# Group products of attention as passes of rounded halves, with the queries' swap on ACT's queue

**Trace summary.** The page is one execution under the profiler, slowest core; times in us unless marked ns, Lnnn a source line. Parts: engine busy times, 40 slices in busy tenths (PEclk is TensorE's granted clock), DMA queues, the critical chain, the costliest instruction groups (busy, mean ns, idle before and its releaser), DMA issues. The chain is left out here.

```text
span 621.3 us, 15836 instructions
## 1 busy us (share of the span) xinstructions
PE 577.5 (93%) x6073; PEld 347.8 (56%) x6073; DVE 489.3 (79%) x758; ACT 427.9 (69%) x678; POOL 434.4 (70%) x432
## 2 busy tenths in 40 slices
PE   9677999999999999789878799999999999999997
PEld 9334556656656665546545355555555555555554
DVE  4344777776757777867558999999999999999996
ACT  0053666655656566536458898988898898989895
POOL 0005566566565666667617799999999899999996
PEclk9798999999999999988799999999999999999999
DMA  8853334234344221323300100000000000000000
GB/s 197 229 142 89 102 109 128 89 101 129 113 127 122 87 89 61 118 81 124 93 22 5 26 2 14 1 14 1 14 1 15 1 0 14 2 14 1 13 2 13
DMA packets 22328, 38.89 MB, mean 63 GB/s; under 512 B 5132, under 2 KB 14476, under 8 KB 22252
## 3 DMA queue, kind: packets, MB, share of 16 engines
q1 hardware_dynamic: 20848, 34.41, 18.7%
q10 hardware_dynamic: 1404, 3.46, 2.2%
HBM read 23.38 MB, written 1.63 MB: 40 GB/s over the span
## 5 line engine op out<-in xcount | busy, mean ns | idle before, releaser
L1263 POOL TENSOR_TENSOR hidden<-act_out 128x392 f32<-128x392 f32 x256 | 268.0, 1067 | 30.2 <-ACT act_out L1220 20.0
L1220 ACT ACTIVATE act_out<-arena,vec 128x784 f32<-128x784 f32 x256 | 234.4, 943 | 32.8 <-DVE arena L175 26.0
L175 DVE TENSOR_TENSOR arena<-psum,scales 128x784 f32<-128x784 f32 x256 | 241.1, 968 | 8.6 <-PE psum L171 4.5
L1128 PE MATMUL psum<-hidden,arena 128*128 128x392 f32 x384 | 157.3, 493 | 0.4 <-POOL hidden L1263 0.4
L796 POOL TENSOR_TENSOR k_sum<-straight,turned 128x392 f32<-128x392 f32 x32 | 34.2, 1069 | 87.4 <-DMA turned<-crossed 87.4
L169 PE MATMUL psum<-f_halves,w_hi 128*128 128x392 f16 x256 | 84.2, 329 | 2.6 <-PEq L213 2.5
L171 PE MATMUL psum<-f_halves,w_lo 128*128 128x392 f16 x256 | 84.3, 329 | 0.0
L170 PE MATMUL psum<-f_halves,w_hi 128*128 128x392 f16 x256 | 84.2, 329 | 0.0
L1128 PEld LDWEIGHTS psum<-hidden,arena 128*128 128x128 f32 x384 | 68.4, 190 | 14.4 <-POOL hidden L1263 0.8
L836 PE MATMUL psum<-arena 120*128 120x392 f32 x128 | 51.8, 539 | 1.1 <-DMA arena<-in_patches 1.1
L170 PEld LDWEIGHTS psum<-f_halves,w_hi 128*128 128x128 f16 x256 | 25.0, 98 | 47.7 <-issue 43.3
(11 more groups left out here) (145 smaller groups left out, 1193.4 us busy)
## 6 DMA issues: line engine op xcount, KB each, us to landing
turned<-crossed SPq DMA_DIRECT2D x128, 98.0 KB, 2.3
arena<-in_patches SPq DMA_DIRECT2D x30, 367.5 KB, 4.3
arena<-in_w SPq DMA_DIRECT2D x16, 256.0 KB, 3.8
scales<-weight_rows SPq DMA_DIRECT2D x8, 392.0 KB, 4.0
out<-result SPq DMA_DIRECT2D x8, 196.0 KB, 1.9
shifts<-in_shifted_w SPq DMA_DIRECT2D x2, 600.0 KB, 10.4
shifts<-in_shifted_w ACTq DMA_DIRECT2D x2, 600.0 KB, 10.9
qkv_raw<-in_w_qkv ACTq DMA_DIRECT2D x1, 768.0 KB, 23.4
```

The source lines that it names most:

```text
L175: nc.vector.tensor_tensor(to[:, c % DEPTH, :].rearrange("p (i t) -> p i t", i=2), psum[:, c % DEPTH, 0:T].unsqueeze(1).broadcast_to([128, ...
L1128: pe.matmul(to, w2_sb[:, c, :], hidden[:, c % HIDDEN, :], start=(c == 0), stop=False).then_inc(down_done, 1)
L1220: nc.scalar.activation(act_out[:, c % DEPTH, :], scaled[:, c % DEPTH, :], ACT.Gelu, bias=vec[:, V_B1 + c:V_B1 + c + 1]).then_inc(gelu_done, 1)
L1263: nc.gpsimd.tensor_tensor(hidden[:, c % HIDDEN, :], act_out[:, c % DEPTH, 0:T], act_out[:, c % DEPTH, T:2 * T], ALU.add).then_inc(hidden_d ...
```

**Starting point.**

- median of 3 runs: 621.92 us
- profiled execution: time, span: 623.13 us, 621.3 us
- PE, DVE, ACT, POOL busy: 577.5, 489.3, 427.9, 434.4 us
- POOL idle before `k_sum` and `q_sum`, for the DMA `turned<-crossed`: 87.4 and 22.1 us
- DMA `turned<-crossed`, issue to landing: 2.3 us
- mean granted TensorE clock: 0.981

**Task.**

```python
h = tok(x)                                   # shifted patches -> conv -> layernorm -> dense
h = h + attn(layernorm(h))                   # 8 heads of 64, 49 tokens an image
h = h + ffn(layernorm(h))                    # 8 experts, the best two of each token

def tok(x):
    xs = concatenate([x, *shift4(x)], axis=-1)
    y = conv(xs, conv_w, strides=(16, 16)) + conv_b        # y: 64 images x 49 tokens x 128
    y = (y - mean(y)) * rsqrt(var(y) + 0.001) * gamma + beta
    return y @ dense_w + dense_b
def attn(x):
    xn = x / max(norm(x), eps) * 128 ** 0.5 * gamma
    q, k, v = split(xn @ w_qkv)
    q, k = rope(q), rope(k)                  # x*cos + rot*sin, rot swaps neighbours (-x2, x1)
    return softmax(q @ k.T * 64 ** -0.5) @ v @ w_out
def ffn(x):
    top_p, _ = top_k(softmax(x @ Wg), 2);  top_p /= sum(top_p)
    return sum(gelu((x * top_p[i]) @ W1 + b1) @ W2 + b2 for i in 0, 1)   # over all experts
```

**Change tried.** From group 2 on the products of a group are made of float32r halves: ACT rounds the operand into `norm_hi` (or `h_hi`), POOL or DVE subtracts it into `norm_lo` (or `h_lo`), and TensorE adds two passes for means and centring and three for the dense product; centring and the third variance go so in all groups but the last. The router takes float16 halves of the tokens and of its weights, and stands two or three slots later. The norm has one step more (`FIRST`) and begins a slot earlier. DVE makes both sine products ahead of the row maximum and the cosine products; ACT's queue starts the queries' swap; SP issues a slot's loads when both swaps have landed. On TensorE a convolution chunk of odd slots moves between the first variance and `weigh`, and the rest, with `dense`, moves within the slot. Cut to its core (`low_square2`, `low_square3` and their upper halves are like those shown):

```diff
+        ones_r = sb("ones_r", [128, 128], F32R, two)
+        centre_r = sb("centre_r", [128, 128], F32R, two)
+        dense_g_hi = sb("dense_g_hi", [128, D], F32R, two)
+        dense_g_lo = sb("dense_g_lo", [128, D], F32R, two)
+        dense_c_hi = sb("dense_c_hi", [128, D], F32R, two)
+        dense_c_lo = sb("dense_c_lo", [128, D], F32R, two)
+        norm_hi = sb("norm_hi", [128, T], F32R, two)
+        norm_lo = sb("norm_lo", [128, T], F32R, two)
+        h_hi = sb("h_hi", [128, T], F32R, two)
+        h_lo = sb("h_lo", [128, T], F32R, two)
...
-            pe.wait_ge(ffn_x_done, a + 1)
+            pe.wait_ge(f_lo_done, a + 1)
+            if a < LAST - 1:
+                pe.wait_ge(h1_done, a + 2)
+            else:
+                pe.wait_ge(log3_done, a + 1)
             for t in range(4):
-                mm = pe.matmul(psum[0:QT, bank, 8 * t:8 * t + 8], ffn_x[:, a % 2, t:T:4], wg_sb[:, :], start=True, stop=True)
+                to = psum[0:QT, bank, 8 * t:8 * t + 8]
+                pe.matmul(to, f_halves[:, a, 0, t:T:4], wg_hi[:, :], start=True, stop=False)
+                pe.matmul(to, f_halves[:, a, 1, t:T:4], wg_hi[:, :], start=False, stop=False)
+                mm = pe.matmul(to, f_halves[:, a, 0, t:T:4], wg_lo[:, :], start=False, stop=True)
...
+            NORM_AT = [(), (-1, 0, 1, 2, 2), (2, 3, 4, 5, 5)]
+            NORM_AT += [(4 * c - 7, 4 * c - 6, 4 * c - 5, 4 * c - 4, 4 * c - 3) for c in range(3, GROUPS)]
+            CONV_AT = [(), (), (0, 0, 1, 1, 1, 1, 1, 1), (2, 3, 3, 3, 4, 4, 4, 4)]
+            CONV_AT += [(4 * c - 11, 4 * c - 11, 4 * c - 11, 4 * c - 10, 4 * c - 10, 4 * c - 9, 4 * c - 8, 4 * c - 8) for c in range(4, GROUPS)]
+            LOAD_AT = [(), (), (-1, -1, -1, 0), (1, 2, 2, 3), (4, 4, 5, 5)]
+            LOAD_AT += [(4 * c - 14, 4 * c - 13, 4 * c - 12, 4 * c - 11) for c in range(5, GROUPS)]
...
-                def turn(n, side):
-                    sp.wait_ge(crossed_done[side], n + 1)
+                def turn_keys(n):
+                    sp.wait_ge(crossed_done[K], n + 1)
                     for e in range(2):
-                        sp.dma_start(turned[e::2, side, :], crossed[1 - e::2, side, :]).then_inc(turned_in[side], 16)
+                        sp.dma_start(turned[e::2, K, :], crossed[1 - e::2, K, :]).then_inc(turned_in[K], 16)
+
+                def turns_landed(n):
+                    sp.wait_ge(turned_in[K], 32 * n + 32)
+                    sp.wait_ge(turned_in[Q], 32 * n + 32)
...
-                    turn(n, K)
-                    turn(n, Q)
+                    turn_keys(n)
+                    turns_landed(n)
...
+                def turn_queries(n):
+                    act.wait_ge(crossed_done[Q], n + 1)
+                    for e in range(2):
+                        act.dma_start(turned[e::2, Q, :], crossed[1 - e::2, Q, :]).then_inc(turned_in[Q], 16)
...
+                    if g >= WHOLE:
+                        act.wait_ge(y_out, 2 * g + 1)
+                        nc.scalar.activation(norm_hi[:, :], square[:, :], ACT.Copy).then_inc(square_hi_done, 1)
...
+                def high_y_normed(g):
+                    act.wait_ge(y_normed_done, g + 1)
+                    nc.scalar.activation(norm_hi[:, :], y_normed[:, :], ACT.Copy).then_inc(y_normed_hi_done, 1)
...
+                def low_y_normed(g):
+                    dve.wait_ge(y_normed_hi_done, g - WHOLE + 1)
+                    nc.vector.tensor_tensor(norm_lo[:, :], y_normed[:, :], norm_hi[:, :].bitcast(F32), ALU.subtract).then_inc(y_normed_lo_done, 1)
...
+                def low_h(a):
+                    dve.wait_ge(h_hi_done, a + 1)
+                    nc.vector.tensor_tensor(h_lo[:, :], residual[:, tokens(a)], h_hi[:, :].bitcast(F32), ALU.subtract).then_inc(h_lo_done, 1)
...
                     if pair(n):
-                        rope(n, K)
+                        cross(n, K)
+                        cross(n, Q)
                     if pair(n - 1):
                         row_maximum(n - 1)
                     if pair(n):
-                        rope(n, Q)
+                        keep_straight(n, K)
+                        keep_straight(n, Q)
                     if n == 0:
                         low_values(0)
                         low_values(1)
-                    for c in norm_groups(n, EVICT):
+                    for c in norm_groups(n, FIRST):
                         scale1(c)
                     for c in norm_groups(n, DENSE):
-                        floor_variance(c)
+                        if c >= WHOLE:
+                            low_square2(c)
                     for c in norm_groups(n, NORM):
                         scale2(c)
                     if j == 0 and group(a):
                         add_residual(a)
                     if j == 1 and group(a):
+                        low_square3(a)
+                    if j == 1 and group(g - 3):
+                        router_top(dve, g - 3, S)
+                    if j == 2 and group(a):
                         norm_ffn(a)
                     if pair(n - 2):
                         normalise(n - 2)
+                    for c in norm_groups(n, FIRST):
+                        if c >= WHOLE:
+                            low_y_normed(c)
+                    if j == 0 and group(a):
+                        low_h(a)
...
                 def variance1(g):
-                    pe.wait_ge(y_out, 2 * g + 1)
                     if g > 0:
                         pe.wait_ge(floored_done, g)
                     if g > 3:
-                        pe.wait_ge(top_done, g - 3)
-                    pe.matmul(in_s, ones_mean[:, :], square[:, :], start=True, stop=True).then_inc(var1_done, 1)
+                        pe.wait_ge(log3_done, g - 3)
+                    if g < WHOLE:
+                        pe.wait_ge(y_out, 2 * g + 1)
+                        pe.matmul(in_s, ones_mean[:, :], square[:, :], start=True, stop=True).then_inc(var1_done, 1)
+                    else:
+                        pe.wait_ge(square_lo_done, g - WHOLE + 1)
+                        pe.matmul(in_s, ones_r[:, :], norm_hi[:, :], start=True, stop=False)
+                        pe.matmul(in_s, ones_r[:, :], norm_lo[:, :], start=False, stop=True).then_inc(var1_done, 1)
 
                 def dense(g):
-                    pe.wait_ge(y_normed_done, g + 1)
                     if g > 0:
                         pe.wait_ge(normed_done, g)
                     if g > 3:
                         pe.wait_ge(ffn_x_done, g - 3)
-                    pe.matmul(in_r, dense_c[:, :], y_normed[:, :], start=True, stop=True).then_inc(dense_done, 1)
-                    pe.matmul(in_s, dense_g[:, :], y_normed[:, :], start=True, stop=True).then_inc(dense_done, 1)
+                    if g < WHOLE:
+                        pe.wait_ge(y_normed_done, g + 1)
+                        pe.matmul(in_r, dense_c[:, :], y_normed[:, :], start=True, stop=True).then_inc(dense_done, 1)
+                        pe.matmul(in_s, dense_g[:, :], y_normed[:, :], start=True, stop=True).then_inc(dense_done, 1)
+                    else:
+                        pe.wait_ge(y_normed_lo_done, g - WHOLE + 1)
+                        pe.matmul(in_r, dense_c_hi[:, :], norm_hi[:, :], start=True, stop=False)
+                        pe.matmul(in_r, dense_c_hi[:, :], norm_lo[:, :], start=False, stop=False)
+                        pe.matmul(in_r, dense_c_lo[:, :], norm_hi[:, :], start=False, stop=True).then_inc(dense_done, 1)
...
+                    pe.wait_ge(h_lo_done, a + 1)
+                    pe.matmul(in_r, centre_r[:, :], h_hi[:, :], start=True, stop=False)
+                    pe.matmul(in_r, centre_r[:, :], h_lo[:, :], start=False, stop=True).then_inc(centre_done, 1)
...
+                    chunks = conv_chunks(n)
+                    between = chunks[:1] if j % 2 == 1 and n > PAIRS else []
                     if pair(n):
                         project(n, K)
                         project(n, Q)
@@ -1019,37 +1183,39 @@
                         values(1)
                     if pair(n - 1):
                         scores(n - 1)
-                    for c in norm_groups(n, EVICT):
+                    for c in norm_groups(n, FIRST):
                         variance1(c)
-                    for c in norm_groups(n, DENSE):
-                        variance2(c)
+                    for c, i in between:
+                        conv(c, i)
                     if j == 0 and group(a):
                         project_out(a, 3)
-                    if j == 1 and group(a):
-                        variance3(a)
                     if pair(n - 2):
                         weigh(n - 2)
                     if pair(n - 1):
                         logits(n - 1)
+                    for c in norm_groups(n, DENSE):
+                        variance2(c)
                     if pair(n + 2) and n > 2:
                         values(n + 2)
-                    for c in norm_groups(n, EVICT):
```

(93 more changed lines are left out.)

89 lines of the change are left out of this document (68 added, 21 removed).

**Predicted.** TensorE was taken to bound most of the attention stage, the round through rotation and softmax from 260 us on. Passes -4, rotation -4 and router +1 gave -7 us: 615 us, range 603 to 627.

**Outcome.** Run time went up by 2.3%.

The changed kernel took 636.21 us (median of 4 runs, 633.01 to 639.81) against 622.71 us for the kernel before beside it: 1.0226 of its time, 95% interval 1.0181 to 1.0271. It is slower. Some executions fall in a slower state and are left out of the ratios, which also are not the quotients of the two medians beside them and can differ from these by a few tenths of a per cent. The profiled execution took 638.31 us, with a span of 636.5 us and a mean granted TensorE clock of 0.968.

The account below looks back on a forecast made before the run.

Parts of the forecast that it names:

- the earlier sine products and the swap on a second queue: In the rotation: shorten it by up to one DVE product, given as 4 us saved, mostly after 220 us.
- The passes: On TensorE: fourteen float32r passes at 0.27 us, 3.8 us, replace about 4.5 us a group; 4 us saved over six groups.
- The premise that what TensorE no longer has to do shortens the stage: Attention stage, TensorE busy 117.57 of 120 us from 100 to 220 us: other engines' changes count only through its waits.
- The handover: At the passage to the last stage: the later router costs about 1 us.
- The four new DVE subtractions a group: On DVE, ahead of the values' lower half: priced like 0.74 us each, 3 us a group, standing against the gains.
- The forecast's own way to slower: Passes at 0.40 us and longer DVE slot hold TensorE's queue: 6 x 1.1 plus some 2 us, about 630; slower by over 1%: 0.21.

**Why the prediction was wrong.**

The forecast was 615 us, 7 us faster. The kernel came out 13.5 us slower (636.21 against 622.71 us), outside the range that ended at 627 us.

**The main cause is that ScalarE's program starts the queries' swap.** With the swap alone put back on SP's queue the kernel took 630.37 us, 1.0110 of the kernel before (1.0042 to 1.0178) instead of 1.0226 (1.0181 to 1.0271). That one edit is worth 1.2 of the 2.3 per cent. Two broader edits agree with it: with the rule that loads wait for both swaps and the order of the sine products undone too, the kernel took 629.94 us (1.0086), and on the kernel before, those three parts alone gave 628.82 us (1.0098). In the profiled executions, 15.2 us apart, 7.1 us arise in the 27 slots behind the first four, 6.6 in the first four and 3.3 at the handover to the last stage, less 1.7 us elsewhere. Putting the swap back took away 5.2 of the 7.1 us.

**The step that failed is that the earlier sine products and the swap on a second queue shorten the rotation, booked as a gain of 4 us.** POOL's waits for the two swaps did fall, from 62.3 to 33.7 us, but its wait for the row maximum rose from 31.1 to 45.6 us. With the three parts alone on the kernel before, the first fell by 18.4 us and the second rose by 15.2: the wait moved on more than it went away. And the forecast booked ScalarE's queue as if it were spare. ScalarE works through its program in order. It now stands until DVE has made the second sine product and both starts are out, 3.09 us ahead of `w_hi`, the rounding of the experts' weights, in one slot, 19.5 us ahead of seven of them; before, it waited there for nothing. In 25 of the 32 slots its next instruction began within 0.11 us of the end of the two starts. The first norm's logarithm stands behind the swap too and waited 3.5 us once, and TensorE waited 2.2 us for the dense product's lower half, none before and none with the swap put back. How much of the cost is the wait for DVE and how much the starting itself is open: with the swap on SP's queue and two unrelated copies started by ScalarE, which wait for nothing, the kernel took 637.46 us (1.0192, 1.0104 to 1.0280).

The Trainium skill, "PSUM — Partial Sum Buffer", section "Engine vs sequencer instructions", calls ScalarE's queue strict first in, first out. The trace agrees, with `w_hi` held 3.09 us by a swap that has nothing to do with it. The Trainium skill, "DMA: Bandwidth & Descriptors", section "Issuing engines are not separate DMA queues", says that starting DMAs on several engines saves only the time of starting them, usually small beside the transfer. Here the saving was not worth the place: the swap took 2.3 us from issue to landing on either queue, and ScalarE stood for 2.8 us in the mean ahead of `w_hi`.

**The passes were sized wrong, on the cautious side, and it did not help.** The forecast took 0.27 us for each of the fourteen float32r passes of a group, 3.8 us, against some 4.5 us for the six float32 products. In the trace at full clock the six passes of the dense product held TensorE 1.16 us, the two of each of the first two means 0.55, the two of the third variance 0.46 and the two of centring 0.43 to 0.66: 3.2 to 3.4 us. Before, the dense product held it 1.43 us, each of the three means 0.86 and centring 0.66: 4.67 us. That is 1.3 to 1.5 us a group, some 8 to 9 us for six groups instead of the 4 us booked. Little of it reached the end. In the whole change, taking the norm's halves out cost nothing measurable (639.40 us, 1.0245); with the three other parts undone, 1.0131 against 1.0086, about 3 us with overlapping intervals. TensorE's busy time from 100 to 220 us did fall, from 117.57 to 110.99 us, and its waits from 56 to 312 us rose from 17.7 to 29.8 us (23.0 with the swap put back). The premise that what TensorE no longer has to do shortens the stage holds only as long as its inputs stand ready, and the same change made some of them late.

**The early norm of group 2 was not in the sum.** A norm with one more step begins a slot earlier, and for the first group that has it six convolution chunks stand in one slot. TensorE was then busy 4.70 of 8 us, and the granted clock was 0.57 in the next 8 us. With the old places of that group and the other three parts undone the ratio went from 1.0086 to 1.0056, about 2 us, but the intervals overlap; in the whole change the same edit gained nothing (1.0229), though the clock stayed at 1.00. That the early norm costs time at the end is not shown.

**The handover was put at 1 us and shows 3.35 us.** From the first product of the experts' network to its first Gelu the traces with the late router have 9.6 us or more, those without 6.3 us. What remains in the best of the variants, 0.56% or 3.5 us, is about this amount. No run moved the router alone, so this is a reading and not shown.

**The four new DVE subtractions a group** were priced at 3 us in the forecast's text but not entered in its sum. TensorE's wait for the values' lower half, which they were feared to lengthen, did grow: from 7.2 to 14.5 us between 56 and 312 us. But it was 12.0 us with the swap put back, 11.8 with the three parts undone, 11.9 with the norm's two subtractions gone as well, and 11.2 with the one of centring gone instead. With only the three parts on the kernel before it was 7.9 us. So neither the swap nor these subtractions explain most of it; what else in the new schedule does stays open.

The forecast's own way to slower, about 630 us, was passes at 0.40 us with some waits: the passes at 0.40 us did not happen, the waits did.

The lower clock does not explain what the swap cost: with the swap put back the mean granted clock from 64 to 312 us was 0.91, lower than the 0.96 of the whole change, and that kernel was faster. With the three parts alone on the kernel before it was 0.97, as without them. Whether the clock has a part in the rest of the loss is not shown.

**What to carry to other kernels.**

Before a transfer moves to a computing engine's queue, read that engine's program as a line: everything behind the start waits for what the start waits for, and for the start itself, so ask which of it the bound engine needs next. A pass saved on the bound engine is worth its time only if its inputs were already there; look at the waits that end last there, not at its busy share. And a step more in a pipeline, or one that stands later, should be looked for at the first and the last turn, which a sum per group does not show: in the traces 6.6 us arose in the first four slots and 3.3 at the handover.

**What the runs showed of the hardware.**

A float32r product of 128x392 holds the next one back 0.17 to 0.19 us in a row of its like, 0.25 us as the first of the row, and 0.28 and 0.27 us in the pairs of the first two means. The lone one in the trace of before held its successor 0.40 us, which misled the forecast. A successor of another kind does not explain it, since the float16 pass behind the last of a row came after 0.19 us; what does was not tested. On ScalarE the two starts of a swap or of two copies took 1.1 to 2.5 us in every slot. Ahead of `w_hi` 0.6 us of that remained as a gap in the mean where the starts had nothing to wait for and ran beside the instruction before, and 2.8 us where they had to wait for DVE first.
